# Sandwich block on one core: TensorE's branch placed behind the first batch's attention, the first batch's way to x2T placed first, fewer unread products

## What was changed

TensorE: `gather_low` moves from between two scores of batch 1 to behind the scores of batch 0, and the branch from behind `attend` of batch 1 to behind `attend` of batch 0. Batch 1's attention is thereby inside the branch, unchanged in its order. The unread products go from 25 to 18 ahead of the first transpose, from 5 to 2+2 around `gather_low`, and the two groups of 12 (ahead of batch 1's scores, and ahead of batch 2's first) go away. `scores(2, 3)` comes behind two `gated` steps instead of ahead of them. ScalarE: the last two sums of low bits and `middle_gated` come ahead of batch 0's softmax, `high_x2(0)` behind the first block of batch 1's softmax instead of the last. VectorE: `total_low` comes ahead of batch 0's low parts; batch 0's `x1_statistics` to `low_x2` come earlier among batch 1's steps; `gated(0, m)` no longer waits for `g_lo`. GpSimd: `add_attention(0)`, `rstd_att(1)` and `add_attention(1)` come earlier. The scratch space of `rest_gated` is a part of `x1` that batches 2 and 3 use later, instead of `hA`.

```diff
--- before.py
+++ after.py
@@ -154,6 +154,8 @@
 
         def flat(tile):
             return tile.rearrange("p t d -> p (t d)")
+
+        g_rest = x1[:, 2:4, :, :].rearrange("p b t d -> p (b t d)")
 
         def orders(usual, others):
             return [others.get(b, usual) for b in range(N)]
@@ -357,14 +359,16 @@
                                  stop=True).then_inc(low_gathered, 1)
 
             def start():
-                keep_warm(25)
+                keep_warm(18)
                 turn_x(0)
                 keep_warm(10)
                 scores(0, 3)
                 scores(0, 0)
                 scores(0, 2)
                 scores(0, 1)
-                keep_warm(5)
+                keep_warm(2)
+                gather_low()
+                keep_warm(2)
                 shift(0, 3)
                 shift(0, 0)
                 shift(0, 1)
@@ -379,37 +383,34 @@
                 attend(0, 0)
                 attend(0, 1)
                 attend(0, 2)
-                keep_warm(12)
-                pe.wait_ge(exp_done[2], 1)
-                scores(1, 2)
-                gather_low()
-                scores(1, 3)
-                pe.wait_ge(att_n_ready, 1)
-                scores(1, 0)
-                pe.wait_ge(att_n_ready, 1)
-                scores(1, 1)
-                keep_warm(6)
-                shift(1, 3)
-                shift(1, 2)
-                shift(1, 1)
-                shift(1, 0)
-                keep_warm(4)
-                pe.wait_ge(exp_done[3], 2)
-                turn_x(2)
-                keep_warm(2)
-                pe.wait_ge(exp_done[0], 2)
-                pe.wait_ge(exp_done[1], 2)
-                attend(1, 3)
-                attend(1, 0)
-                attend(1, 1)
-                attend(1, 2)
 
             def main(general):
                 def ramp():
-                    keep_warm(12)
-                    scores(2, 3)
+                    pe.wait_ge(exp_done[2], 1)
+                    scores(1, 2)
+                    scores(1, 3)
+                    pe.wait_ge(att_n_ready, 1)
+                    scores(1, 0)
+                    pe.wait_ge(att_n_ready, 1)
+                    scores(1, 1)
+                    keep_warm(6)
+                    shift(1, 3)
+                    shift(1, 2)
+                    shift(1, 1)
+                    shift(1, 0)
+                    keep_warm(4)
+                    pe.wait_ge(exp_done[3], 2)
+                    turn_x(2)
+                    keep_warm(2)
+                    pe.wait_ge(exp_done[0], 2)
+                    pe.wait_ge(exp_done[1], 2)
+                    attend(1, 3)
+                    attend(1, 0)
+                    attend(1, 1)
+                    attend(1, 2)
                     gated(general, 0, 0)
                     gated(general, 0, 1)
+                    scores(2, 3)
                     pe.wait_ge(att_n_ready, 2)
                     scores(2, 1)
                     pe.wait_ge(att_n_ready, 2)
@@ -1213,7 +1214,7 @@
 
             def middle_gated():
                 act.wait_ge(g_rest_ready, 1)
-                nc.scalar.copy(g_mid[:, :], flat(hA)[:, 0:GATED]).then_inc(g_mid_ready, 1)
+                nc.scalar.copy(g_mid[:, :], g_rest).then_inc(g_mid_ready, 1)
 
             def fetch(column, function):
 
@@ -1239,6 +1240,9 @@
                 high_aT(0)
                 sum_low_bits(3)
                 sum_low_bits(0)
+                sum_low_bits(4)
+                sum_low_bits(1)
+                middle_gated()
                 softmax(0, 3)
                 softmax(0, 0)
                 softmax(0, 1)
@@ -1246,14 +1250,11 @@
                 high_xT(1)
                 scale_eps(0)
                 high_aT(1)
-                sum_low_bits(4)
-                sum_low_bits(1)
-                middle_gated()
                 softmax(1, 3)
+                high_x2(0)
                 softmax(1, 0)
                 softmax(1, 1)
                 softmax(1, 2)
-                high_x2(0)
                 scale_eps(1)
                 high_aT(2)
                 high_xT(2)
@@ -1525,9 +1526,6 @@
                 minus(x2_split[:, 1, :], flat(x2n), x2_split[:, 0, :]).then_inc(x2_lo_ready, 1)
 
             def gated(b, m):
-                if b == 0:
-
-                    dve.wait_ge(g_lo_ready, 1)
                 dve.wait_ge(gate_ready[m], b + 1)
                 nc.vector.scalar_tensor_tensor(hA[:, m, :], hid_bank[2 * (m % 2) + 1][:, :],
                                                columns[:, S2 + m:S2 + m + 1], gate[:, m, :],
@@ -1587,6 +1585,7 @@
                 spread_max(0, 2)
                 spread_max(0, 0)
                 spread_max(0, 1)
+                total_low()
                 round_weights(3)
                 normalize_x(1)
                 low_e(0, 3)
@@ -1604,21 +1603,20 @@
                 find_max(1, 2)
                 find_max(1, 3)
                 find_max(1, 0)
+                x1_statistics(0)
+                aggregate(ln_x1, 0)
                 find_max(1, 1)
                 spread_max(1, 2)
                 spread_max(1, 3)
                 spread_max(1, 0)
                 spread_max(1, 1)
-                x1_statistics(0)
-                aggregate(ln_x1, 0)
+                normalize_x1(0)
                 normalize_x(2)
+                low_x2(0)
                 low_e(1, 3)
                 low_e(1, 0)
-                normalize_x1(0)
                 low_e(1, 1)
                 low_e(1, 2)
-                total_low()
-                low_x2(0)
                 round_weights(4)
                 attention_statistics(1)
                 aggregate(ln_att, 1)
@@ -2064,12 +2062,12 @@
 
             def rest_gated():
                 pool.wait_ge(w_ready[0], 1)
-                nc.gpsimd.tensor_tensor(flat(hA)[:, 0:GATED], w_raw[:, WEIGHT_PARTS[0]], g_hi[:, :],
+                nc.gpsimd.tensor_tensor(g_rest, w_raw[:, WEIGHT_PARTS[0]], g_hi[:, :],
                                         ALU.subtract).then_inc(g_rest_ready, 1)
 
             def low_gated():
                 pool.wait_ge(g_mid_ready, 1)
-                nc.gpsimd.tensor_tensor(g_lo[:, :], flat(hA)[:, 0:GATED], g_mid[:, :], ALU.subtract).then_inc(g_lo_ready, 1)
+                nc.gpsimd.tensor_tensor(g_lo[:, :], g_rest, g_mid[:, :], ALU.subtract).then_inc(g_lo_ready, 1)
 
             nc.gpsimd.memset(ident[:, :], 0.0).then_inc(consts_zeroed, 1)
             nc.gpsimd.memset(minus_half[:, :], -0.5).then_inc(consts_zeroed, 1)
@@ -2090,14 +2088,14 @@
                 high_xn(1)
                 rstd_att(0)
                 rstd(ln_x, 2)
+                add_attention(0)
                 low_xn(1)
-                add_attention(0)
                 rstd(ln_x1, 0)
+                rstd_att(1)
                 high_xn(2)
+                add_attention(1)
                 low_xn(2)
-                rstd_att(1)
                 low_gated()
-                add_attention(1)
                 rstd(ln_x, 3)
                 rstd(ln_x1, 1)
                 high_xn(3)
```

## The computation

```python
def attn(x, w_lhs, w_rhs):
    lhs, rhs = x * w_lhs, x * w_rhs
    attn = softmax(einsum('nsd,ntd->nst', lhs, rhs), axis=2)
    return einsum('nst,ntd->nsd', attn, x)

def tlin(x, w, s):
    return einsum('bsi,oi->bso', x, w) * s

def ffn(x, ...):
    h = silu(tlin(x, w1_w, w1_s)) * tlin(x, w2_w, w2_s)
    h = gelu(tlin(h, h1_w, h1_s))
    h = gelu(tlin(h, h2_w, h2_s))
    return tlin(h, w3_w, w3_s)

x = x + layernorm(attn(layernorm(x), w_lhs, w_rhs))
x = x + layernorm(ffn(layernorm(x), ...))
```

## Where the time went without the edit

| What | Before |
| --- | --- |
| time, median of 3 | 496.24 us (495.88 to 496.33) |
| span of the profiled execution | 494.3 us |
| its TensorE (PE) busy | 473.3 us, 96% |
| its VectorE (DVE) / ScalarE (ACT) busy | 404.2 us, 82% / 406.1 us, 82% |
| its GpSimd (POOL) busy | 255.9 us, 52% |
| chain of waits that ended last | PE 86%, DVE 6%, ACT 4% |
| `x2T` transposing DMA, issue to landing, median | 3.1 us |
| `keep_warm(10)` from 11.04 us on | 2.58 us |
| `keep_warm(12)` behind the branch, from 43.87 us on | 4.35 us |

### Its profile

One profiled execution on the slowest core, in us unless ns is written; L12 is line 12 of the kernel. 1 busy time (PEld: TensorE's weight loads), 2 busy tenths in 40 slices (PEclk: granted clock), 3 DMA queues, 4 the chain that ended last, 5 costly groups with the idle time before them and its releaser, 6 DMA issues.

```text
span 494.3 us, 8151 instructions
## 1 busy us (share of the span) xinstructions
PE 473.3 (96%) x2643; PEld 354.5 (72%) x2643; DVE 404.2 (82%) x1208; ACT 406.1 (82%) x715; POOL 255.9 (52%) x269
## 2 busy tenths in 40 slices
PE   8896999999999999999999999999999999989992
PEld 6665686868777776767777776767777786858671
DVE  2996888989898999889898888889898988867532
ACT  3563889999898989899898988899898988888971
POOL 4264055383827376473836366474735465373434
PEclk9998999999999999999999999999999999999997
DMA  8002010010201111020101110020101010011101
GB/s 310 11 21 46 0 23 22 15 31 3 49 16 22 44 21 44 2 63 1 42 24 21 44 44 22 1 64 2 44 0 44 1 44 0 2 42 19 46 1 42
DMA packets 22554, 16.01 MB, mean 32 GB/s; under 512 B 17648, under 2 KB 17648, under 8 KB 22512
## 3 DMA queue, kind: packets, MB, share of 16 engines
q1 hardware_dynamic: 22512, 15.48, 11.6%
HBM read 7.09 MB, written 4.19 MB: 23 GB/s over the span
## 4 chain that ended last, share of the span: by engine, by line
PE 86%; DVE 6%; ACT 4%; POOL 2%; issue 2%; POOLq 0%; DVEq 0%; ACTq 0%
PE hid_bank L327 47%; PE hid_bank L257 10%; PE score_bank L257 8%; PE score_bank L327 6%; PE score_bank L297 3%; PE hid_bank L268 3%; PE score_bank L299 3%; PE score_bank L298 3%; PE score_bank L284 3%; PE score_bank L262 3%; DVE row_max L1493 1%; DVE hA L1532 1%; POOL hC_lo L2057 1%; ACT L1220 1%; ACT gate L1181 1%
## 5 line engine op out<-in xcount | busy, mean ns | idle before, releaser
L327 PE MATMUL hid_bank<-hB_hi,w_hi 128*128 128x512 f32 x256 | 104.6, 409 | 0.2 <-DVE hB_lo L1543 0.2
L327 PE MATMUL hid_bank<-hA_hi,w_hi 128*128 128x512 f32 x256 | 104.5, 408 | 0.3 <-DVE hA L1532 0.3
L327 PE MATMUL hid_bank<-hA_lo,w_hi 128*128 128x512 f32 x256 | 101.3, 396 | 0.0
L327 PE MATMUL hid_bank<-hB_lo,w_hi 128*128 128x512 f32 x256 | 101.3, 396 | 0.0
L2057 POOL TENSOR_TENSOR hC_lo<-hC,hC_hi 128x512 fp32r<-128x512 f32 x64 | 81.3, 1290 | 38.4 <-ACT hC_hi L1192 37.9
L2023 POOL TENSOR_SCALAR ln_x_var_eps<-ln_x_mean_var 128x4 f32<-128x4 f32 x32 | 12.5, 390 | 133.5 <-DVE ln_x_mean_var L1460 132.4
L1191 ACT ACTIVATE hC<-hid_bank,columns 128x512 f32<-128x512 f32 x64 | 44.2, 691 | 28.6 <-PE hid_bank L327 27.8
L257 PE MATMUL hid_bank<-x2T,g_hi 128*128 128x512 f16 x256 | 62.9, 381 | 1.8 <-DMA x2T<-x_split 0.9
L1532 DVE SCALAR_TENSOR_TENSOR hA<-hid_bank,columns,gate 128x512 f32<-128x512 f32 x64 | 46.6, 747 | 18.9 <-ACT gate L1181 18.6
L1220 ACT ACT_TABLE_LOAD x47 | 60.3, 1283 | 1.5 <-PEq L2241 0.7
L327 PEld LDWEIGHTS hid_bank<-hA_hi,w_hi 128*128 128x128 f32 x256 | 48.3, 189 | 11.3 <-DVE hA L1532 1.5
(11 more groups left out here) (84 smaller groups left out, 1099.0 us busy)
## 6 DMA issues: line engine op xcount, KB each, us to landing
x_in<-x_dram SPq DMA_DIRECT2D x16, 256.0 KB, 2.8
out_dram<-y_out SPq DMA_DIRECT2D x16, 256.0 KB, 2.3
w_raw<-weights_dram SPq DMA_DIRECT2D x5, 512.0 KB, 6.4
w_raw<-weights_dram SPq DMA_DIRECT2D x1, 256.0 KB, 4.3
x2T<-x_split SPq DMA_TRANSPOSE x16, 3.1
columns<-columns_dram SPq DMA_DIRECT2D x1, 9.5 KB, 5.5
```

Source lines behind the costliest of these rows:

```text
L327: mm = nc.tensor.matmul(bank[:, :], lhs, rhs, start=(k == order[0] and n == 0), stop=(k == order[-1] and n == len(pairs) - 1))
```

## Expected

TensorE was taken to bound the kernel from about 58 us on, so only the start counted: 1.4 + 3.7 - 1.2 - 0.3 = 3.6, plus a few tenths, 4 us off 496.24. Expected 492.2 us, range 489.8 to 494.9.

## On the chip

Run time stayed within half a per cent, down by 0.25%.

| What | Before | After |
| --- | --- | --- |
| time, median of 9 runs each | 495.78 us | 494.39 us |
| range | 494.66 to 496.96 us | 493.99 to 495.63 us |
| ratio, 95% interval | | 0.9975 (0.9964 to 0.9986) |
| span of the profiled execution | 494.3 us | 492.0 us |
| mean granted clock over the span | 0.991 | 0.985 |

The ratio is a gain of 1.2 us (0.7 to 1.8) where 4.0 us were forecast. Two later measurements of the same kernel beside other kernels gave ratios of 0.9982 (0.9970 to 0.9994) and 0.9973 (0.9962 to 0.9984), so the size stands. The time itself, 494.39 us, lies at the slow end of the forecast span of 489.8 to 494.9; it is the gain that came out at a third.

What follows compares the result with a forecast made beforehand.

Steps and rivals of the forecast that it cites:

- TensorE bounds the kernel from about 58 us on, so what the start gains is carried to the end one for one: Whole kernel: what the first three batches lose at the start reaches the end one for one; nothing behind is touched.
- The first transpose starts 1.4 us earlier, a gain of 1.4 us: Kernel start: with 18 instead of 25 unread products, TensorE's first transpose starts at about 9.3 instead of 10.68 us.
- VectorE's wait of 3.7 us ahead of batch 2's first row maximum goes away: Behind the old branch, 45.52 to 49.21 us: VectorE's 3.69 us wait goes, as score and gated products follow attend directly.
- The branch's 3.24 us are mostly covered in the new place, and the low clock behind it costs 1.2 us: Behind batch 0's attention: VectorE's normalizing hides all but a few tenths; slower batch 1 score products cost VectorE some 1.2 us.
- The moved statistics cost 0.3 us: Batch 1's softmax: moved statistics delay it by 1.2 us and save less later; 0.3 us charged.
- The slower case: Around batch 2's scores: idle TensorE, low clock, some 40 products slower, 6 to 8 us, about 499 us; slower 0.07.
- The few tenths for not waiting between gated steps: Gated steps: a few tenths of a us more gained from not waiting between them, added to the 3.6 us sum.

## Review

### Why the prediction was wrong: behind the jump TensorE stood without instructions, which the prediction left out

The forecast was 4.0 us less than 496.24. Measured was 1.2 us less (ratio 0.9975, 0.9964 to 0.9986). The main cause of the missing part: behind the branch's new place TensorE stops after five products with nothing to wait for, for 0.39, 1.96 and 1.42 us in three traces, and the low clock that follows its idleness there lasts longer (to 33.4, 34.8 and 34.9 us, against 29.8 to 30.7 in four traces without a gap). With the executed instructions unchanged and only nine never executed products added ahead of the jump's target, the gap disappears and the kernel takes 492.75 us beside 495.06, a cost of 2.3 us that is due to the place of the code in memory; a first run of it gave a ratio of 0.9923, 3.8 us under the kernel before. That the stop is the loading of code is inferred from the instruction packets named in point 4.

1. "TensorE bounds the kernel from about 58 us on, so what the start gains is carried to the end one for one": right within the spread of the traces. The stretch from layer 1's run of 22 products to the end is 436.1 us before and 435.8, 435.9 and 436.3 in three traces of the changed kernel; over all the variants traced it is 435.8 to 437.1.

2. "The first transpose starts 1.4 us earlier, a gain of 1.4 us": right in the traces (10.68 to 9.21 us), too large in time. With 18 instead of 25 unread products alone the kernel took 495.00 us beside 495.53, and the interval ends at 1.1 us. The start read from one trace was itself a draw: with 25 products the transpose began at 10.12, 10.68 and 10.97 us in three traces.

3. "VectorE's wait of 3.7 us ahead of batch 2's first row maximum goes away": right, with 3.2 us in place of 3.7. Without the 12 unread products behind the branch, and nothing else changed, the kernel took 492.82 us beside 495.85, a gain of 3.2 us by the ratio; the 3.69 us wait is gone from its trace, and two waits for the gate of batch 0 (1.18 and 0.79 us) follow. Of the edits tried alone this one gains by far the most. It needs neither the branch's new place nor the new order of the other engines.

4. "The branch's 3.24 us are mostly covered in the new place, and the low clock behind it costs 1.2 us": this is the step that failed. The covering was right: the first score starts 0.14, 0.14 and 0.40 us after the end of VectorE's low part that it needs. The clock was named rightly too: the granted clock was 0.65 from 25 to 30 us and 0.66 from 30 to 35, after 3 us in which TensorE did nothing, and a product then took 0.43 us from start to start, 0.20 more than at the full clock. What the step put at nothing is a stop of TensorE behind the jump. Before the change, 12 unread products stood behind the branch, nothing waited for them, and shifting that kernel's code changed nothing (495.81 us beside 496.20). In the new place batch 1's scores stand there, and VectorE waited 1.92 us at their row maxima in the first trace, 2.57 and 2.72 in two others, where 1.2 were forecast for the clock and nothing for a stop. With the code shifted and the gap away the waits were 1.46 us (0.36 + 0.59 + 0.51) and 1.03, near the forecast. Without any branch, and with the same idleness, there was no gap either, and the kernel took 493.24 us beside 495.53; 12 unread products that kept the clock up there brought batch 1's last row maximum 1.05 us earlier, so the 1.2 us for the clock was about right.

The Trainium skill has a mechanism in Runtime: NRT & Kernel Launch, Instruction fetch mechanics: code comes in blocks of 16 KiB by DMA, fetched ahead in sequence, and "Branching breaks sequential prefetch". The trace agrees as far as it goes: in the trace with the gap of 1.42 us, the only packet between 26.5 and 29 us is one of 0.02 MB on the instruction queue, at 28.0 us, and TensorE goes on at 30.69. The shifted kernel has that packet too, at 27.6 us, and no gap; so the packet alone is no sign of a stop. That the shift puts more loaded instructions ahead of the point where the next block is needed would explain both, but no run shows which instruction lies in which block.

By how much the stop alone and the longer low clock share the 2.3 us was not separated. In the traces with the gap the clock is low for about 3.4 us longer at batch 1's scores, which at half speed are up to 1.7 us of products (an estimate: 3.4 / 2), and the stops are 0.39 to 1.96 us; either is large enough for much of it.

5. "The moved statistics cost 0.3 us": the two traces put it at about 0.5 (1.17 us ahead of the last row maximum, 0.69 returned behind it, other moved steps included). That cost was not isolated: putting them back alone, with `normalize_x1(0)` left where the change has it, made the kernel 2.5 us slower (497.54 us beside 494.99), because TensorE's transpose of batch 2, ahead of batch 1's attention, then waited 2.71 us.

6. "The slower case: TensorE idles around batch 2's scores, the clock falls again, and some 40 products run slow": the fall came (0.70 from 45 to 50 us, 0.85 in a second trace), but only scores of batch 2 and gated products ran in it in the first trace, and it cost nothing that the traces show. From batch 1's diagonals of the row maximum to layer 1's 22 products it took 22.39 and 22.41 us with that low stretch and 22.42 in the trace of the same kernel without it, so none of it reached layer 1. It was not there at all in the two shifted traces.

The early branch gained nothing. Put back behind batch 1's attention, with the 12 products ahead of batch 1's scores, and all else as changed, the kernel took 492.99 us beside 494.99, with the granted clock at 1.00 throughout the scores. With the code shifted the two places can't be told apart: 492.75 us with the early branch and 492.78 with the late one.

That the shifted kernel lands near the forecast of 492.2 us is partly luck: of the sum 1.4 + 3.7 - 1.2 - 0.3 the first term was too large (at most 1.1 us, 0.5 measured) and the second was 3.2 when measured alone. The few tenths for not waiting between gated steps were not tested.

### What to carry to other kernels

A runtime branch on a busy engine can cost twice: the jump itself (3.1 to 3.5 us without a product in the traces with the late branch) and, in some layouts of the code, a second stop a few instructions behind its target (0.39 to 1.96 us here). The second is not bound to come: the kernel before without its 12 unread products had scores directly behind the jump, showed no such gap, and was 3.2 us faster for it. So look in the trace for an "issue" gap in the middle of a group with no wait. If there is one, shift the code by a few unexecuted instructions before judging a reordering. And take fillers away one group at a time: here one deleted line was worth more than the whole rearrangement.

### What the hardware showed that was not expected

- The place of code in memory alone moved the time by 2.3 us (495.06 to 492.75), with the same instructions executed, in the kernel whose early branch is followed by batch 1's scores; the kernel before did not notice (0.9998).
- The same program on the same inputs draws different clocks. Behind some 3 us of idleness of TensorE (3.0 to 3.4) the clock returned at 33.4 to 34.9 us in three traces of the changed kernel, which have the gap, and at 29.8 to 30.7 us in four traces of variants without it; a second low stretch around batch 2's scores came in two of the three traces of the changed kernel, and at 50 to 54 us in the kernel without branch and with 12 unread products. One trace pair gave 2.3 us (spans 494.3 and 492.0) where nine runs each gave 1.2 us; the traced run of the changed kernel was the fastest of its nine (493.99 us).
- A DMA packet for instructions began 2.3 to 2.7 us before TensorE went on (27.2 to 29.49 us, and 28.0 to 30.69 us), with no other DMA traffic between 26.5 and 29 us in the second of these traces. A kernel whose code was shifted had such a packet at 27.6 us and did not stop.
